# Causal mask of the shifted scores as an identity-times-triangle matmul in place of VectorE adds

### What does this kernel compute?

```python
xn = _layernorm(x, axis=-1)
x = x + attn(xn, qkv_w, qkv_b, out_w, out_b) + ffn(xn, ...)
# attn
qkv = (x @ qkv_w.T + qkv_b).reshape(b, t, 3, H, D)      # q, k, v: (b, H, t, D)
q = _rope(q)
k = _rope(k)
scores = jnp.einsum('bhqd,bhkd->bhqk', q, k) / np.sqrt(D)
scores = jnp.where(causal, scores, -jnp.inf)
attn = jax.nn.softmax(scores, axis=-1)
out = jnp.einsum('bhqk,bhkd->bqhd', attn, v).reshape(b, t, c)
return out @ out_w.T + out_b
# ffn: gelu(xt @ Wg.T) * (xt @ Wu.T) @ Wd.T, with Wg, Wu, Wd dequantized
```

### Which lines change?

Two bf16 tiles are added, the triangle `triT` and an identity `idc`, copied by VectorE after the values of both sequences are kept. In each step of shifted scores, the first matmul of a bank opens the accumulation and none closes it; one matmul for each bank, identity times the broadcast triangle, adds the mask on the diagonal blocks (2 blocks of 128 columns, or 4 where the fill is the second key tile) and closes it. The function `causal` and its semaphore go, and `exps` waits for TensorE's semaphore. The decoding of the last slices on VectorE stands in one piece behind `hidden(NTILES - 1)`.

```diff
--- before.py
+++ after.py
@@ -99,6 +99,8 @@
         emb_sb = sb("emb_sb", [P, T], F32)
         mask_sb = sb("mask_sb", [P, T + P], F32)
         mask_q_sb, mask_k_sb = mask_sb[:, 0:T], mask_sb[:, T:]
+        triT = sb("triT", [P, P], BF16)
+        idc = sb("idc", [P, P], BF16)
         warm = sb("warm", [P, 512], F16)
         table_out = sb("table_out", [P, 2], F16)
         idf = sb("idf", [P, P], F32)
@@ -173,7 +175,7 @@
         x_low = [sem(f"x_low{tt}") for tt in range(SUB)]
         proj_ready, qk_high, v_ready, v_kept = (
             sem("proj_ready"), sem("qk_high"), sem("v_ready"), sem("v_kept"))
-        bias_added = sem("bias_added")
+        bias_added, triT_ready = sem("bias_added"), sem("triT_ready")
         rope_done = [sem(f"rope_done{b}") for b in range(NB)]
         qk_low = [sem(f"qk_low{b}") for b in range(NB)]
         bits_ready, val_ready, w_high, w_low_first, w_low = (
@@ -184,8 +186,8 @@
         gate_ready, up_ready, gelu_done, inter_ready, inter_high, inter_low = (
             sem("gate_ready"), sem("up_ready"), sem("gelu_done"), sem("inter_ready"), sem("inter_high"),
             sem("inter_low"))
-        shifted_ready, exp_done, masked, pv_done, oT_kept = (
-            sem("shifted_ready"), sem("exp_done"), sem("masked"), sem("pv_done"), sem("oT_kept"))
+        shifted_ready, exp_done, pv_done, oT_kept = (
+            sem("shifted_ready"), sem("exp_done"), sem("pv_done"), sem("oT_kept"))
         o_ready, rden_ready, o_taken, att_high, att_low, attT_ready, attT_kept = (
             sem("o_ready"), sem("rden_ready"), sem("o_taken"), sem("att_high"), sem("att_low"), sem("attT_ready"),
             sem("attT_kept"))
@@ -479,7 +481,7 @@
                 n, f = m // (2 * FILLS) * 2 + m % 2, fill(m)[2]
                 if f == 0 and n >= PROBS:
                     act.wait_ge(pv_done, n - PROBS + 1)
-                act.wait_ge(masked, m + 1)
+                act.wait_ge(shifted_ready, m // 2 + 1)
                 nc.scalar.activation(pT[:, n % PROBS, f, :], shifted_bank(m)[:, :], ACT.Exp, scale=D ** -0.5)\
                     .then_inc(exp_done, 1)
 
@@ -677,14 +679,6 @@
                     dve.wait_ge(inter_low, n - INTER_RING + 1)
                 nc.vector.scalar_tensor_tensor(out=inter[:, n % INTER_RING, :], in0=bU[n % 2][:, :], scalar=1.0 / WSF,
                                                in1=gel[:, n % 2, :], op0=ALU.mult, op1=ALU.mult).then_inc(inter_ready, 1)
-
-            def causal(m):
-
-                dve.wait_ge(shifted_ready, m // 2 + 1)
-                heads = 2 if fill(m)[2] < 2 else HEADS
-                s = shifted_bank(m)[:, :].rearrange("p (h t) -> p h t", h=heads)[:, :, 0:P]
-                nc.vector.tensor_tensor(s, s, mask_k_sb[:, :].unsqueeze(1).broadcast_to([P, heads, P]), ALU.add)\
-                    .then_inc(masked, 1)
 
             def normalise(tt):
                 dve.wait_ge(o_ready, tt + 1)
@@ -738,6 +732,9 @@
             dve.wait_ge(const_in, 2 * 16)
             keep_v(0)
             keep_v(1)
+            dve.wait_ge(idh_in, 16)
+            nc.vector.tensor_copy(triT[:, :], mask_k_sb).then_inc(triT_ready, 1)
+            nc.vector.tensor_copy(idc[:, :], idh[:, :]).then_inc(triT_ready, 1)
             for n in range(NTILES):
                 if n in (SHIFT0, SHIFT1):
                     shift(n // SHIFT1)
@@ -753,18 +750,12 @@
                     hidden(n)
             code_bits(DOWN0 + 1)
             code_values(DOWN0 + 1)
-            for m in range(NB * NFILLS):
-                causal(m)
-                if m == 1:
-                    hidden(NTILES - 1)
-                    high_of_weights(DOWN0 + 1)
-
-                if m in (7, 13):
-                    code_bits(DOWN0 + 2 + m // 13)
-                if m in (9, 15):
-                    code_values(DOWN0 + 2 + m // 15)
-                if m in (11, 17):
-                    high_of_weights(DOWN0 + 2 + m // 17)
+            hidden(NTILES - 1)
+            high_of_weights(DOWN0 + 1)
+            for s in (DOWN0 + 2, DOWN0 + 3):
+                code_bits(s)
+                code_values(s)
+                high_of_weights(s)
             for tt in range(SUB):
                 normalise(tt)
             dve.wait_ge(xres_ready, 1)
@@ -888,8 +879,16 @@
                 for n in range(2 if f < 2 else HEADS):
                     for m in (2 * u, 2 * u + 1):
                         rows, i = head_rows(HEADS * fill(m)[1] + (2 * f + n if f < 2 else n), KSHIFT)
-                        last = mm(shifted_bank(m)[:, n * w:(n + 1) * w], ks[rows, b, i, kt * P:(kt + 1) * P],
-                                  qs[rows, b, i, T - w:T], start=True, stop=True)
+                        mm(shifted_bank(m)[:, n * w:(n + 1) * w], ks[rows, b, i, kt * P:(kt + 1) * P],
+                           qs[rows, b, i, T - w:T], start=n == 0, stop=False, skip_group_check=True)
+                heads = 2 if f < 2 else HEADS
+                if u == 0:
+                    pe.wait_ge(triT_ready, 2)
+                for m in (2 * u, 2 * u + 1):
+
+                    diagonal = shifted_bank(m)[:, :].rearrange("p (h t) -> p h t", h=heads)[:, :, 0:P]
+                    last = mm(diagonal, idc[:, :], triT[:, :].unsqueeze(1).broadcast_to([P, heads, P]), start=False,
+                              stop=True, skip_group_check=True)
                 last.then_inc(shifted_ready, 1)
 
             def values(n):
```

### What does the profiler show before the change?

One profiled execution on the slowest core, in us unless ns is written; L12 is line 12 of the kernel. 1 busy time (PEld: TensorE's weight loads), 2 busy tenths in 40 slices (PEclk: granted clock), 3 DMA queues, 4 the chain that ended last, 5 costly groups with the idle time before them and its releaser, 6 DMA issues.

```text
span 136.1 us, 2311 instructions; the slowest of 8 cores (133.2 to 136.1 us)
## 1 busy us (share of the span) xinstructions
PE 109.9 (81%) x826; PEld 60.3 (44%) x826; DVE 101.9 (75%) x272; ACT 51.3 (38%) x91; POOL 67.7 (50%) x49
## 2 busy tenths in 40 slices
PE   6939990899399598904359989889889999999992
PEld 2219980344133143301023334334555555798981
DVE  4758939986999999604999999999998993222223
ACT  4093372134113150007110433337775876413130
POOL 8555347435969680006999285941966140031200
PEclk9995999599959999995555999999999999999999
DMA  4997545659865519975200015630000000000013
GB/s 128 168 318 191 101 121 186 150 130 196 142 199 203 168 56 163 206 171 150 110 0 2 0 39 138 184 113 0 7 5 0 0 7 0 0 0 5 0 36 118
DMA packets 10771, 13.32 MB, mean 98 GB/s; under 512 B 1032, under 2 KB 6088, under 8 KB 10760
## 3 DMA queue, kind: packets, MB, share of 16 engines
q1 hardware_dynamic: 10760, 13.18, 38.4%
HBM read 10.32 MB, written 2.82 MB: 97 GB/s over the span
## 4 chain that ended last, share of the span: by engine, by line
DMA 30%; DVE 29%; PE 20%; issue 9%; SPq 7%; ACT 2%; POOL 1%; DVEq 0%; ACTq 0%; POOLq 0%
DMA scale<-ws_scales 11%; PE bank L962 11%; DMA stack<-qk_space 8%; DMA wo_in<-in_out_wT 7%; DVE W L613 6%; DVE bank L657 5%; DVE bits L598 4%; DVE inter L678 3%; SPq L268 3%; DVE bank L686 3%; PE bank L789 3%; DMA ws_scales<-sc 2%; DVE qk_space L635 2%; DMA xs<-in_x 2%; SPq L280 2%
## 5 line engine op out<-in xcount | busy, mean ns | idle before, releaser
L789 PE MATMUL bank<-xT,W 128*128 128x512 f16 x192 | 50.6, 420 | 8.9 <-ACT gel L466 5.2
L367 POOL TENSOR_TENSOR W<-val,scale 128x1024 f16<-128x1024 f16 x11 | 25.1, 2278 | 23.9 <-DVE val L608 18.8
L789 PEld LDWEIGHTS bank<-xT,W 128*128 128x128 f16 x192 | 19.0, 106 | 35.7 <-issue 13.8
L962 PE MATMUL bank<-W 128*128 128x256 f16 x192 | 24.7, 273 | 0.0
L389 POOL TENSOR_TENSOR W<-inter,W 128x512 f16<-128x512 f32 x16 | 20.9, 1326 | 0.0
L657 DVE CUSTOM_DVE_ANT_0 bank<-bank,mask_sb 128x128 f32<-128x128 f32 (+1 forms) x64 | 20.7, 389 | 0.0
L962 PEld LDWEIGHTS bank<-W 128*128 128x128 f16 x192 | 17.6, 98 | 4.2 <-issue 1.9
L466 ACT ACTIVATE gel<-bank 128x512 f32<-128x512 f32 x16 | 9.5, 596 | 22.3 <-PE bank L789 22.3
L598 DVE TENSOR_SCALAR bits<-code 128x512 int32<-128x512 int32 x24 | 17.7, 778 | 0.0
L471 ACT ACTIVATE W<-inter 128x512 f16<-128x512 f32 x16 | 10.1, 629 | 17.5 <-DVE inter L678 17.5
L613 DVE TENSOR_TENSOR W<-val,scale 128x1024 f16<-128x1024 f16 x12 | 12.7, 1060 | 4.3 <-DMA scale<-ws_scales 4.2
(11 more groups left out here) (69 smaller groups left out, 114.3 us busy)
## 6 DMA issues: line engine op xcount, KB each, us to landing
code<-in_codes SPq DMA_DIRECT2D x12, 256.0 KB, 7.1
scale<-ws_scales SPq DMA_DIRECT2D x12, 256.0 KB
stack<-qk_space SPq DMA_DIRECT2D x8, 256.0 KB
qs<-stack SPq DMA_DIRECT2D x4, 192.0 KB, 5.2
ks<-stack SPq DMA_DIRECT2D x4, 192.0 KB, 5.6
xs<-in_x SPq DMA_DIRECT2D x2, 256.0 KB, 3.4
w_space<-in_qkv_wT SPq DMA_DIRECT2D x1, 512.0 KB, 6.3
out<-res SPq DMA_DIRECT2D x4, 128.0 KB, 1.7
```

The lines of the kernel that those rows point to most:

```text
L367: nc.gpsimd.tensor_tensor(W[:, :, 1, slice_cols(s)], val[:, s % 2, :, :].bitcast(F16), scale[:, s % SCALE_SLOTS, 1, :].unsqueeze(1).broadc ...
L789: last = mm(dst, lhs(a, pl), rhs(a, pr), start=start and n == 0, stop=stop and n == len(terms) - 1, skip_group_check=True)
L962: last = mm(out_sums(s4, tail), inter16(n, pl)[:, s4 // 2, (s4 % 2) * P:(s4 % 2 + 1) * P], W[:, par, pr, cols], start=n == 0 and s4 % 2 == ...
```

### How fast was the old version?

| | before |
|---|---|
| time, median of 3 (lowest to highest) | 139.0 us (138.65 to 139.11) |
| profiled execution: span of the slowest core | 136.1 us |
| spans of the 8 cores | 133.2 to 136.1 us |
| TensorE busy, of the span | 109.9 us (81%) |
| VectorE busy | 101.9 us (75%) |
| ScalarE busy | 51.3 us (38%) |
| GpSimd busy | 67.7 us (50%) |
| mask adds on VectorE (L686), 24 | 11.0 us, mean 510 ns |
| first and last mask add start at | 94.7 and 113.6 us |

### What did the forecast say?

The prediction took TensorE to bound the stage in which the masks are added. It summed 139.0 + 3.5 (mask matmuls) - 0.8 (closed wait) = 141.7 us, range 140.8 to 142.8.

### Faster or slower?

The edit cost 2.2% of the run time.

The changed kernel took 142.17 us as the median of five executions (140.52 to 142.62), against 139.0 us (138.65 to 139.31), also of five. The ratio is 1.0217, with a 95% interval of 1.0129 to 1.0306: slower. Measured again later, beside the experiments, it took 140.09 us against 137.54 us, a ratio of 1.0143 (1.0098 to 1.0188). A ratio here is an estimate of its own and not the quotient of the two medians beside it; its interval says how far it can be trusted. In microseconds the first ratio is 3.0 us (1.8 to 4.3), the second 2.0 us (1.3 to 2.6).

A forecast was written before the change was run, and what follows sets the result against it.

The forecast's parts named there:

- TensorE bounds the stage.: Stage where masks are added: TensorE sets the time, recording one wait, 0.8 us, between 90 and 134 us.
- 16 matmuls of 256 columns and 8 of 512 cost 3.5 us.: Mask matmuls added on TensorE: 1.75 us for the 256-column ones plus 1.75 us for the 512-column ones.
- The one wait of 0.8 us closes.: TensorE's wait for the first fills' exponentials, before the shifted scores at 99.10: it disappears, saving 0.8 us.
- ScalarE does not become the limit.: Exponentials on ScalarE: about 1.05 us a pair, less than TensorE's work of a step.
- The weight loads hide, but small stalls at the handover may add some tenths.: Mask matmuls on TensorE: hidden weight loads; switching from 50-row score matmuls to 128-row ones may add tenths of a us.
- The two copies cost nothing.: Copies building the bf16 triangle and identity: they fall in a stretch waiting for DMA, adding no time.
- Nothing behind the last mask takes up the delay.: TensorE after the last mask: no gap there, so all of the delay reaches the end.
- The way to the other side: Masked stage: VectorE passes set the pace, their 4.1 us come back, giving 138.4 us; over 0.3% faster given 6%.

### Why was the prediction right?

The prediction was 141.7 us, range 140.8 to 142.8, slower. The time was 142.17 us (before: 139.0), and the direction and the mechanism were those forecast: the kernel got slower because TensorE, already full in the last stage, took on 24 matmuls that cost 3.48 us there, while VectorE, whose passes went, had not been holding it up by more than 0.98 us. One allowance and one reason did not hold, as told below; neither moved the sum much.

- "TensorE bounds the stage." Right. Its recorded wait there was 0.8 us in 44 us. With the mask added on both engines at once, so that VectorE's work stayed whole, the stretch from the first shifted-score matmul to the end was 43.32 us, exactly that of the changed kernel, and the kernel was slower by 1.59% (1.04 to 2.14%) where the change beside it was slower by 1.43% (0.98 to 1.88%).
- "16 matmuls of 256 columns and 8 of 512 cost 3.5 us." Right: 3.48 us, the difference of that stretch between the changed kernel (43.32 us) and one without the mask (39.84 us). Issuing each twice added 3.46 us more. The price was taken from how fast the down matmuls followed one another in the chain of waits, 2.62 us for 24, and not from the mean duration of one in the table (273 ns), which would have given well over double. The Trainium skill, in "TensorE: Matmul & The Clock Gate" under Back-to-back issue gap, gives 262 cycles for 256 columns at the full clock of 2.4 GHz. An estimate from that figure is 109 ns, and the trace agrees: 2.62 us for 24. The same section puts matmuls of 512 columns in a sustained stream of weight loads and matmuls at about 131 ns each. Here four of them took 0.88 us, 220 ns each, at a granted clock of 1.00, and the measurement decides.
- "The one wait of 0.8 us closes." Right in kind, slightly small: without the mask on either engine the stretch fell from 40.82 to 39.84 us, 0.98 us. The wait that the trace names was worth 0.84 us, and a second one of 0.14 us, in front of the last step of shifted scores, is not in the list of waits; it is seen only by comparing starts. The net is then 3.48 - 0.98 = 2.50 us, where the prediction had 2.7. The reason given, that the exponentials now follow the matmuls at once, was not needed: with the mask on both engines they still waited for VectorE, and TensorE recorded no wait for them and kept to the same 43.32 us. The mask matmuls take long enough to cover the wait. Nor was the wait due to the passes alone. Both exponentials in question followed a pass that stood behind a weight multiplication of 1.64 or 1.70 us on VectorE.
- "ScalarE does not become the limit." Right: after the change TensorE recorded no wait for an exponential, while ScalarE stood idle for 5.6 us waiting for the mask matmuls.
- "The weight loads hide, but small stalls at the handover may add some tenths." The loads did hide, and the allowance missed: a pair cost 0.23 or 0.44 us, about its columns at 109 ns for 256, and doubling the mask matmuls added as much as the first set had cost.
- "The two copies cost nothing." Right: alone they gave a ratio of 0.9995 (0.9953 to 1.0036), though together they hold VectorE for about 0.85 us.
- "Nothing behind the last mask takes up the delay." Right within the noise: the second measurement of the change shows 2.55 us by the medians and 2.0 us (1.3 to 2.6) by the ratio, and the 2.50 us of the stretch lie inside. The stretch runs to the last matmul, so nothing on TensorE took the delay up.
- The way to the other side was that the chain of waits, which puts 4.1 us on the VectorE passes, sets the pace. It would have needed the kernel without any mask to be 4 us faster than before; it was 0.5% faster (0.14 to 0.90%), about 0.7 us. A chain shows one path, and where two engines are both full it may run through either; its share is not what is won by removing the work.

The first measurement showed 3.2 us by the medians, 0.7 us more than the stretch explains, but its ratio allows anything from 1.8 to 4.3 us, so the 0.7 us may be noise. On the eight cores of the kernel before, the stretch began between 89.77 and 92.73 us, about 31 us after the output weights had arrived and ScalarE took them up (58.83 to 61.85 us). That scatter of loads ahead of the stretch is larger than the 0.7 us, and the second measurement did not repeat the 0.7 us. That the scatter made them up was not shown by itself.

The Trainium skill says in "Perfetto Trace Analysis", Identifying the Most-Contended Engine, that the busy share of matmuls does not tell well how close TensorE is to its limit. The profiles bear that out: TensorE's busy time rose by 2.0 us (109.9 to 111.9) for 3.48 us of added work, and the kernel with the two copies alone, whose matmuls are those of the kernel before, showed 107.5 us.

### What carries over to other kernels?

Where two engines are both nearly full, list the waits of the one that ends the kernel, and compare its start times with the columns that it has to stream; only its waits can be won back, here 0.98 us for 11.0 us of VectorE work removed. Before you move work away from the engine that such a wait names, look at what stands in front of it there: here a weight multiplication of 1.64 us, and putting it later is worth trying first, though no run here tried it. A matmul added to a full TensorE cost its columns, 109 ns for 256, even for an identity times a constant, so moving elementwise work onto it pays only where it has gaps. The chain of waits names a path, not a price.

### What did the runs show of the hardware?

The cast of the 128x128 fp32 triangle to bf16 took 0.82 to 0.83 us on VectorE, in the changed kernel and in every other that has it, and that of an fp16 identity of the same shape 0.18 us right behind it. In the kernel with the copies alone the first ended at 27.35 us, within 0.1 us of a weight multiplication on GpSimd (24.64 to 27.27 us), and in the changed kernel it was the same (27.95 and 27.87 us). That fits the slowing told next, but the cast was not run apart from GpSimd's work.

The decoding on VectorE, now in one piece, ran slower next to GpSimd. Timelines of VectorE and of GpSimd in the changed kernel, then of VectorE in the kernel before:

```profile
103.87 2.69 DVE L600 TENSOR_SCALAR bits<-code 128x512 int32<-128x512 int32 x2
```

```profile
103.30 2.64 POOL L369 TENSOR_TENSOR W<-val,scale 128x1024 f16<-128x1024 f16 x1 [0.69 <-DVE val L610]
```

```profile
106.12 0.75 DVE L598 TENSOR_SCALAR bits<-code 128x512 int32<-128x512 int32 x2
```

The same pair of instructions took 0.75 us at a time when GpSimd was idle and 2.69 us while it multiplied weights. In the kernel before, the mask passes stood between the decoding steps and kept this pair apart from GpSimd's work, but not all of them: a weight multiplication at 95.94 us, beside one on GpSimd (94.91 to 97.04 us), took 1.64 us, while one of the same shape in the changed kernel at 103.27 us, started 0.03 us ahead of GpSimd's in the timeline above, took 0.69 us. No run took GpSimd's work away, so this is read from what ran at the same time. In the changed kernel it cost nothing, as TensorE never waited for those weights; in a kernel bound by VectorE it would.
